# Score rows of five query groups by one transpose and a DRAM broadcast, in a two-layer graph attention kernel

## The edit

`spread_s` stays for groups 0 to 2 and for layer 1. For groups 3 to 7 VectorE puts the score columns of 20 tiles side by side (`far_col`), one TensorE transpose turns them, ScalarE copies the 20 rows out of PSUM (`far_rows`), a DMA stores them in DRAM, and one DMA for each group spreads a row of 512 to all 128 partitions of `s_row`. `other_queries` now works in steps 9 to 15 of group 0 and 10 to 22 of group 1 (`OTHERS_AT`; `T` is 32, `GT` is 4). The nodes come in two loads: tiles 4 to 11 once the adjacency of group 0 has landed, tiles 12 to 31 once that of group 1 has. `nodes_T` of groups 3 to 7 is not loaded.

```diff
@@ -61,7 +61,9 @@
     OWN_ROWS_AT, OWN_AT = 17, 19
     EXP_NEG_AT, LATER_EXP_NEG_AT = 28, 25
     WEIGHTS_AT, LATER_WEIGHTS_AT = 16, 14
-    OTHERS_AT = (5, 7, 9, 11, 13, 15, 17, 19, 21)
+    OTHERS_AT = (9, 12, 15, T + 10, T + 12, T + 13, T + 14, T + 16, T + 17, T + 18, T + 20, T + 21, T + 22)
+    NEAR = 3
+    TURN_ROWS_AT, KEEP_ROWS_AT = 0, 2
     ROWS_AT = (2, 7, 12)
     LATER_ROWS_AT = (T - 1, 4, 9)
     LAST_ACC_AT, LAST_DEN_AT = 2, 4
@@ -118,6 +120,9 @@
         nd8_col = sb("nd8_col", [P, 2, T], F32)
         s_col = sb("s_col", [P, T + GT], F32)
         s8_col = sb("s8_col", [P, GT], F32)
+        far_col = sb("far_col", [P, T - NEAR * GT], F32)
+        far_rows = sb("far_rows", [T - NEAR * GT, P], F32)
+        far_dram = nc.dram_tensor("far_rows_dram", (G - NEAR, B), F32, kind="Internal").ap()
         s_over = sb("s_over", [P, T + GT], F32)
         s_rest = sb("s_rest", [P, T + GT], F32)
         ends = sb("ends", [P, 2], F32)
@@ -155,6 +160,12 @@
         first_nodes_in = sem("first_nodes_in")
         nodes_in = sem("nodes_in")
         chunk_in = [[sem(f"chunk_in{s}_{c}") for c in range(CHUNKS)] for s in range(SLOTS)]
+        rest_nodes_in = sem("rest_nodes_in")
+        far_cols_made = sem("far_cols_made")
+        far_rows_turned = sem("far_rows_turned")
+        far_rows_kept = sem("far_rows_kept")
+        far_rows_out = sem("far_rows_out")
+        s_row_in = [sem(f"s_row_in{i}") for i in range(2)]
         nodes_T_in = [sem(f"nodes_T_in{i}") for i in range(2)]
         query_weights_done = sem("query_weights_done")
         query_weights_kept = sem("query_weights_kept")
@@ -248,10 +259,14 @@
             return 16 * ((n if n < G else OWN_GROUP) // SLOTS + 1)
 
         def s_use(n):
-            return 2 * n
+            return 2 * n if n < NEAR else G + NEAR
 
         def u_use(m):
-            return 2 * m + 1 if m < LAST else 2 * G + 2
+            return 2 * m + 1 if m < NEAR else m + NEAR if m < G else m + NEAR + 1
+
+        def far_loads(n):
+
+            return (n - NEAR) // 2 + 1
 
         def u_cells():
 
@@ -326,13 +341,23 @@
             sp.dma_start(values[0][:, :, :], entities).then_inc(values_in, 16)
             load_nodes_T(0)
             sp.dma_start(x[:, 0:GT, :], nodes[:, 0:GT, :]).then_inc(first_nodes_in, 16)
+
+            sp.wait_ge(chunk_in[0][CHUNKS - 1], 16)
+            sp.dma_start(x[:, GT:NEAR * GT, :], nodes[:, GT:NEAR * GT, :]).then_inc(nodes_in, 16)
             load_nodes_T(1)
-
-            sp.wait_ge(chunk_in[0][CHUNKS - 2], 16)
-            sp.dma_start(x[:, GT:T, :], nodes[:, GT:T, :]).then_inc(nodes_in, 16)
-            for g in range(2, G):
-                sp.wait_ge(rows_spread, s_use(g - 2) + 1)
-                load_nodes_T(g)
+            sp.wait_ge(rows_spread, s_use(0) + 1)
+            sp.wait_ge(chunk_in[1][CHUNKS - 1], 16)
+            load_nodes_T(2)
+            sp.dma_start(x[:, NEAR * GT:T, :], nodes[:, NEAR * GT:T, :]).then_inc(rest_nodes_in, 16)
+            sp.wait_ge(far_rows_kept, 1)
+            sp.dma_start(far_dram.rearrange("g (t p) -> (g t) p", p=P), far_rows[:, :]
+                         ).then_inc(far_rows_out, 16)
+            sp.wait_ge(far_rows_out, 16)
+            for n in range(NEAR, G):
+
+                sp.wait_ge(scored, first_step(n - 1))
+                sp.dma_start(s_row[:, n % 2, :], far_dram[n - NEAR:n - NEAR + 1, :].to_broadcast([P, B])
+                             ).then_inc(s_row_in[n % 2], 16)
 
             sp.wait_ge(normed, G + 1)
             sp.dma_start(out.rearrange("(p t) f -> p t f", t=GT),
@@ -573,6 +598,11 @@
                 else:
                     nc.scalar.activation(s_row[:, n % 2, :], row_bank(n)[:, :], ACT.Identity,
                                          bias=shift[:, 0:1]).then_inc(rows_kept, 1)
+
+            def keep_far_rows():
+                act.wait_ge(far_rows_turned, 1)
+                nc.scalar.copy(far_rows[:, :], row_bank(NEAR - 1)[0:far_rows.shape[0], 0:P]
+                               ).then_inc(far_rows_kept, 1)
 
             def keep_u(m):
 
@@ -682,8 +712,10 @@
                         keep_sums(den=FIRST)
                     if jt == SPLIT + 7:
                         keep_sum_T()
-                if n < G and jt == due(KEEP_S_AT, n):
+                if (n < NEAR - 1 or n == G - 1) and jt == due(KEEP_S_AT, n):
                     keep_s(n + 1)
+                if n == NEAR - 1 and jt == KEEP_ROWS_AT:
+                    keep_far_rows()
                 if n < G and jt == due(KEEP_U_AT, n):
                     keep_u(n + 1)
                 exp_step(k)
@@ -721,18 +753,22 @@
                 room = few_products.shape[1] // 2
                 dve.wait_ge(nodes_in, 16)
                 for first in range(GT, T, room):
+                    if first == NEAR * GT:
+                        dve.wait_ge(rest_nodes_in, 16)
                     tiles = slice(first, min(first + room, T))
-                    at = step(dve.tensor_tensor(few_products[:, 0:tiles.stop - first, :], x[:, tiles, :],
+                    here = few_products[:, room:room + tiles.stop - first, :]
+                    at = step(dve.tensor_tensor(here, x[:, tiles, :],
                                                 over(w_all[:, 0, QUERIES, :], tiles.stop - first),
                                                 ALU.mult))
                     yield
                     dve.wait_ge(dve_step, at)
-                    at = step(dve.tensor_reduce(s_col[:, tiles],
-                                                few_products[:, 0:tiles.stop - first, :],
-                                                AX.X, ALU.add))
+                    at = step(dve.tensor_reduce(s_col[:, tiles], here, AX.X, ALU.add))
                     yield
                     dve.wait_ge(dve_step, at)
-                offsets(0, slice(GT, T))
+                    offsets(0, tiles)
+                    yield
+                dve.tensor_scalar(far_col[:, :], s_col[:, NEAR * GT:T], (1 - SLOPE) * UNIT,
+                                  shift[:, 0:1], ALU.mult, ALU.add).then_inc(far_cols_made, 1)
                 yield
 
             def offsets(layer, tiles):
@@ -849,7 +885,10 @@
             def score_step(k):
                 n, jt = divmod(k, T)
                 if jt == 0:
-                    dve.wait_ge(rows_kept, s_use(n) + 1)
+                    if NEAR <= n < G:
+                        dve.wait_ge(s_row_in[n % 2], 16 * far_loads(n))
+                    else:
+                        dve.wait_ge(rows_kept, s_use(n) + 1)
                 if k == 0:
                     dve.wait_ge(cols0_made, 1)
                 if n == G and jt % GT == 0:
@@ -1241,6 +1280,9 @@
                 if k == first_step(1):
 
                     pe.wait_ge(sum_kept, 1)
+                if k == first_step(NEAR - 1):
+
+                    pe.wait_ge(far_rows_kept, 1)
                 if n == G and jt == (G - 1) * GT:
 
                     pe.wait_ge(normed, G)
@@ -1311,6 +1353,13 @@
                     pe.wait_ge(guard_read, n + 1)
                 pe.matmul(row_bank(n)[:, :], query_weights[h:h + HALF, :], nodes_T_sb[h:h + HALF, :],
                           start=True, stop=True).then_inc(rows_spread, 1)
+
+            def turn_far_rows():
+
+                pe.wait_ge(far_cols_made, 1)
+                pe.wait_ge(rows_kept, u_use(NEAR - 1) + 1)
+                pe.transpose(row_bank(NEAR - 1)[0:far_col.shape[1], 0:P], far_col[:, :], ident[:, :]
+                             ).then_inc(far_rows_turned, 1)
 
             def spread_own_s():
 
@@ -1362,8 +1411,10 @@
                     guard_sums(n + 1)
                 if n in LATE and jt == TURN_GUARD_AT:
                     turn_sums(guard_copy(n + 1))
-                if n < G - 1 and jt == due(S_AT, n):
+                if n < NEAR - 1 and jt == due(S_AT, n):
                     spread_s(n + 1)
+                if n == NEAR - 1 and jt == TURN_ROWS_AT:
+                    turn_far_rows()
                 if n == G - 1 and jt == due(S_AT, n):
                     spread_own_s()
```

## The computation

```python
# layer 0 (entity_embs: 4096 x 64)
scores = (x @ W @ a1)[:, None] + (entity_embs @ W @ a2)[None, :]
e = where(adj > 0, leaky_relu(scores, 0.2), -9e15)
h = elu(softmax(e, axis=1) @ entity_embs + x)
x = layernorm(x + h)
# layer 1
Wh = x @ W.T
e = where(adj > 0, leaky_relu((Wh @ a1)[:, None] + (Wh @ a2)[None, :], 0.2), -9e15)
x = layernorm(x + elu(softmax(e, axis=1) @ Wh))
```

## The kernel as it stood

| | before |
|---|---|
| time, median of 3 | 357.64 us (356.17 to 358.4) |
| profiled execution, its own time | 359.4 us, span 357.3 us |
| cores in that execution | 352.8 to 357.3 us, granted clock 0.948 to 0.954 |
| TensorE matmul busy | 308.4 us, 86% |
| VectorE busy | 281.7 us, 79% |
| ScalarE busy | 210.2 us, 59% |
| GpSimd busy | 173.5 us, 49% |
| chain that ended last | TensorE 50%, VectorE 21%, DMA 12%, issue 11% |
| TensorE waiting for adjacency DMA | 3 waits, 11.5 and 4.3 us by line |
| `spread_s` matmuls (L1312) | 16 of 701 ns mean, two to a group |
| VectorE, 8 tiles of `other_queries` (L725, L730) | 688 ns to multiply, 680 ns to sum |
| rest of the nodes, 896 KB in one load | 14.8 us from issue to landing |

### Its profile

One profiled execution on the slowest core, in us unless ns is written; L12 is line 12 of the kernel. 1 busy time (PEld: TensorE's weight loads), 2 busy tenths in 40 slices (PEclk: granted clock), 3 DMA queues, 4 the chain that ended last, 5 costly groups with the idle time before them and its releaser, 6 DMA issues.

```text
span 357.3 us, 5581 instructions; the slowest of 8 cores (352.8 to 357.3 us)
## 1 busy us (share of the span) xinstructions
PE 308.4 (86%) x1938; PEld 90.1 (25%) x1938; DVE 281.7 (79%) x541; ACT 210.2 (59%) x369; POOL 173.5 (49%) x250
## 2 busy tenths in 40 slices
PE   3251489599999999999999999999999998998990
PEld 2010122033232322222232222222222322422340
DVE  2781299078778789979988997998899899789815
ACT  0020166258767667767677686766767865676730
POOL 8860000011065546877576677746585685744001
PEclk9995569699999999999999999999999999999997
DMA  7999999999997998499599949940000000000000
GB/s 156 181 179 173 202 174 177 170 171 176 171 172 129 150 168 147 71 146 172 100 146 162 171 76 160 159 89 3 0 0 3 0 2 1 2 0 0 3 0 15
DMA packets 5995, 37.28 MB, mean 104 GB/s; under 512 B 720, under 2 KB 1104, under 8 KB 1744
## 3 DMA queue, kind: packets, MB, share of 16 engines
q0 software_dynamic: 4608, 33.56, 57.2%
q1 hardware_dynamic: 1360, 3.38, 3.6%
HBM read 70.35 MB, written 0.13 MB: 197 GB/s over the span
## 4 chain that ended last, share of the span: by engine, by line
PE 50%; DVE 21%; DMA 12%; issue 11%; POOL 2%; ACT 2%; another core or an unknown queue 1%; POOLq 0%; DVEq 0%; ACTq 0%
PE acc L1248 24%; DVE score L863 14%; PE sums L1261 11%; DMA edges<-in_adj_dram 8%; PE score L1230 7%; DMA x<-in_nodes_dram 4%; PE sums L1203 3%; PE acc L1221 2%; PE acc L1203 1%; ACT probs L557 1%; PE acc L1282 1%; DVE u_wide L840 1%; DVE heights L825 1%; PE acc L1312 1%
## 5 line engine op out<-in xcount | busy, mean ns | idle before, releaser
L863 DVE SCALAR_TENSOR_TENSOR score<-s_row,nd_col,edges 128x512 f32<-128x512 f32 x288 | 222.4, 817 | 33.3 <-ACT probs L557 30.3
L557 ACT ACTIVATE probs<-score,d_col 128x512 f32<-128x512 f32 x288 | 180.8, 689 | 84.6 <-PE score L1230 84.5
L1248 PE MATMUL acc<-probs,values 128*64 128x512 f32 x576 | 141.7, 611 | 0.0
L1261 PE MATMUL sums<-probs,den_ones 128*9 128x512 f32 x576 | 71.0, 606 | 0.0
L1230 PE MATMUL score<-u_rows,ones_b 32*128 32x512 bf16 x288 | 51.9, 393 | 7.4 <-DVE score L863 6.0
L1248 PEld LDWEIGHTS acc<-probs,values 128*64 128x64 f32 x576 | 35.3, 137 | 59.1 <-issue 46.9
L359 POOL DMA_DIRECT2D edges<-in_adj_dram x32 | 17.9, 569 | 56.2 <-DVE score L863 55.4
L1230 PEld LDWEIGHTS score<-u_rows,ones_b 32*128 32x128 bf16 x288 | 12.9, 91 | 86.2 <-DVE score L863 53.9
L1203 PE MATMUL sums<-edges,guard_weights 128*8 128x512 bf16 x192 | 13.2, 413 | 12.1 <-DMA edges<-in_adj_dram 11.5
L411 POOL TENSOR_TENSOR tmp_a<-value_sum,dens 128x256 f32<-128x256 f32 x7 | 6.9, 981 | 29.7 <-DVE dens L891 16.1
L1261 PEld LDWEIGHTS sums<-probs,den_ones 128*9 128x9 f32 x576 | 12.0, 91 | 30.0 <-issue 29.9
(11 more groups left out here) (204 smaller groups left out, 288.4 us busy)
## 6 DMA issues: line engine op xcount, KB each, us to landing
edges<-in_adj_dram POOLq DMA_DIRECT2D x32, 1024.0 KB, 26.0
values<-in_entities_dram SPq DMA_DIRECT2D x1, 1024.0 KB, 7.7
nodes_T_sb<-in_nodes_T_dram SPq DMA_DIRECT2D x8, 128.0 KB, 9.7
x<-in_nodes_dram SPq DMA_DIRECT2D x1, 896.0 KB, 14.8
x<-in_nodes_dram SPq DMA_DIRECT2D x1, 128.0 KB, 18.8
out_dram<-values SPq DMA_DIRECT2D x1, 128.0 KB, 1.8
w_sb<-n_weights_of_layers_dram SPq DMA_DIRECT2D x1, 98.0 KB, 2.0
```

The lines of the kernel that those rows point to most:

```text
L557: nc.scalar.activation(probs[:, k % PROBS, :], score[k % BANKS][:, :], ACT.Exp, bias=d_col[:, layer_of(n), jt:jt + 1], scale=BIG).then_inc ...
L863: dve.scalar_tensor_tensor(out=score[k % BANKS][:, :], in0=s_row[:, n % 2, :], scalar=nd8_col[:, layer_of(n), jt:jt + 1], in1=edges[:, edg ...
L1248: ins = pe.matmul(acc[m % 2][h:h + HALF, :], values[layer_of(n)][:, jt, :], probs[:, k % PROBS, :], start=k < first_step(m) + 2, stop=k >= ...
L1261: last = pe.matmul(sums[q * QUAD:q * QUAD + WINDOWS + 1, :], den_ones[:, :], probs[:, (b * QUADS + q) % PROBS, :], start=b * QUADS == firs ...
```

## Forecast, written ahead of the run

The prediction took DMA to bound the kernel until about 67 us, then TensorE, busy nearly without a gap. Gains of 4 us early and 4 us in the middle, less 1 us, made 7 us: 350.5 us, range 346.5 to 355 us.

## Timing with the edit

Run time went down by 0.57%.

| | before | changed |
|---|---|---|
| time, median of 20 | 356.89 us (356.17 to 359.24) | 354.33 us (353.56 to 358.69) |
| ratio | | 0.9943, 95% interval 0.9924 to 0.9963 |
| profiled execution, spans of the cores | 352.8 to 357.3 us | 349.1 to 351.8 us |
| TensorE matmul busy | 308.4 us | 304.9 us |
| VectorE busy | 281.7 us | 283.1 us |

The change makes the kernel about 2 us faster (0.57% by the ratio, 2.6 us between the medians), where 7 us were forecast. A second pair on another chip gave 356.65 and 354.29 us, ratio 0.9928 (0.9908 to 0.9949).

A forecast was written before the change was run, and what follows sets the result against it.

The forecast's parts named there:

- Early part: Up to the adjacency of group 1: 20 node tiles loaded behind it bring its last chunk forward 3.8 us; put at 4 us.
- TensorE's wait of 4.33 us: TensorE's sums over the adjacency of group 1, waiting for the last chunk; most of this wait was to go.
- slow counting: Quad of counts behind that wait, 3.60 us against 1.90 later; a shorter wait may spare part of the 1.7 us.
- Middle part: Groups 2 to 6 each lose a pair of spreading matmuls, 1.12 us on TensorE; 0.8 us of each counted, 4 us in all.
- counter-case: Group 1's column work costs 5 us, group 2's adjacency is 3.8 us late, the middle gains nothing: about 362 us; slower 0.06.
- The loss: VectorE's 5 us of columns in group 1 and ScalarE's wait for the transpose starting group 2: about 1 us lost.
- The next limit: Adjacency of group 2, in the strongest opposing case only: late by the 3.8 us of nodes loaded beside it.
- the late nodes: Nodes loaded behind the adjacency of group 1: they should land more than 5 us ahead of step 42.
- the store and the broadcasts: DMA of the new score rows: some 25 us before they are needed, so they cost nothing.

## Review

### Why the prediction was wrong: 2 us instead of 7

The forecast was 350.5 us, from 357.64: 4 us gained early by loading most of the nodes later, 4 us in the middle by fewer matmuls, 1 us lost. Measured were 354.33 us beside 356.89 us, ratio 0.9943. That this lies inside the range of 346.5 to 355 us is luck: the kernel before came out 0.75 us below the time that the forecast started from, and 0.75 us more would have been outside. The change itself is well under half of the one forecast.

**The main cause.** The change gains about 2 us because the adjacency of group 1 lands 2.8 to 4.1 us earlier. It does not gain more because VectorE, not TensorE, sets the length of groups 3 to 6: each of them lost 1.05 us of TensorE's work and kept its length to 0.01 us.

**What the gain hangs on.** The early landing reaches the end of the slowest core only together with something that the forecast gave no price: the change also drops the loads of the transposed nodes for groups 3 and 4, 128 KB each, which the kernel before issues while the adjacency streams in. With the nodes and their columns moved alone, the score rows still made by `spread_s` and those loads kept, the ratio to the kernel before was 0.9994; the same with the loads moved behind the adjacency of group 3, 0.9926. With the two loads put back into the changed kernel it was 1.0015, where the changed kernel has 0.9943 and 0.9928. With the new score rows alone, the nodes loaded as before, it was 0.9978. This holds for the slowest core, which is the time: with the loads kept, or put back, the median core still gained 1.3 and 1.55 us, against 2.6 us in the changed kernel. How the loads act is shown in part. With them kept, the adjacency of group 3 landed at 118.4 us instead of 114.1, on a chip on which the kernel before is 2.7 to 2.9 us slower than on the others; TensorE waited up to 3.45 us for it, and on the three cores with the longest waits its granted clock then fell to 0.50 to 0.52 and group 2 took 37.1 to 37.6 us. With them put back, it landed at 115.0 us, no later behind the adjacency of group 1 than in the changed kernel, and what makes the slowest core lose 2.4 us there stays open.

**Early part: right in size.** The forecast said that loading 20 tiles of nodes behind the adjacency of group 1 brings its last chunk some 3.8 us forward, and put 4 us on it. On the median core the chunk landed at 64.2 us before (second profile) and at 60.1 and 61.4 us after (two profiles), and group 1 started at 79.18 us before and at 74.71 and 75.41 us after. That most of TensorE's wait of 4.33 us for it would go did not hold on the slowest core, where 2.59 us were left; on the median core the wait was 2.5 us before and 1.2 and 0.9 us after. The hope that a shorter wait also spares slow counting behind it came true on most cores. In the two profiles of before, 11 of 16 cores had a granted clock of 0.50 to 0.64 over the 3.2 us that begin 1 us after the wait, near the lower of TensorE's two levels (1.2 and 2.4 GHz), and took 15.6 to 16.9 us from the landing to the first exponential of group 1; the other five had 1.00 and took 14.1 us. In the two profiles of the changed kernel 2 of 16 had 0.54 and took 15.7 us, one of them the slowest core of the first profile, and 14 had 1.00 and took 14.1 us. The length of the wait alone does not tell which: 1.76 us went with 0.54 on one core and 2.83 us with 1.00 on another.

**Middle part: wrong, and the main cause of the missing time.** The forecast counted 0.8 us for each of five groups, 4 us, since TensorE loses a pair of matmuls of 1.05 us and ScalarE had stood idle behind it. Groups 3 to 5 took 31.43 us before and 31.42 us after, group 6 32.20 and 32.21 us. With the new rows alone group 2 gained 0.33 us and the later groups nothing. VectorE's scores of these steps start at the same time within the group to 0.03 us before and after, though ScalarE's exponentials between them came up to 1.6 us earlier: TensorE got ahead and then stood still for VectorE, twice 0.4 us in a group where it was once. VectorE ends last there: in 8.6 us without a gap it writes seven score tiles and does 13 small operations of `guard` and the denominators between them. The test: with GpSimd's work beside it cut to a quarter, the small operations took 0.25 to 0.35 us instead of 0.57 to 0.75 us, the period of a group fell to 30.54 us before the change and to 29.49 us after it, so that the whole 1.05 us showed, and the change was worth 6.2 us. The step that failed is the forecast's reading that, with VectorE in the chain, 0.8 us of each pair would still come to the end; it was 0.33 us in one group and 0.01 us or less in the others. The forecast had named what happened, that VectorE ends last there and the middle part gains nothing, but only in its counter-case.

GpSimd's part in it fits what the Trainium skill states in "SBUF — State Buffer", section "SBUF: two separate sides": VectorE and GpSimd share a pair of ports to SBUF, and between a VectorE operation with two inputs in SBUF and a GpSimd operation that reads SBUF it is an exclusive lock, so that the one that comes second waits for the whole instruction of the other. The traces agree: the operation on `heights` that took 0.16 us in the opening, with GpSimd idle, took 0.69 us beside GpSimd's instructions of 0.7 to 1.3 us, and 0.27 us where these were cut; and each of the four slow small operations, all with two inputs in SBUF, ends within 0.1 us after the GpSimd instruction beside it.

**The loss: right in size.** The forecast took 1 us off for the column work in group 1 and the transpose. Group 1 went from 31.33 us to between 31.96 and 32.02 us in every kernel with GpSimd's whole work that has the columns there, and stayed at 31.32 us with the new rows alone. The transpose at the start of group 2 cost nothing that shows: without a wait for DMA group 2 takes 31.75 us with the columns made in group 1 and 31.76 us with all of them made in group 0.

**The next limit: missed.** The forecast weighed a late adjacency of group 2; it was that of group 3. The DMA engines move some 170 GB/s without a pause until it is in, and it landed at 114.1 us before and at 113.5 and 113.9 us after, hardly earlier, while TensorE came for it 4 us earlier. On the slowest core in the second profile of before it landed at 114.5 us, 2.6 us before the sums over it start and 4.0 us before they reach its last chunk; after the change TensorE waits over 0.5 us for it on 8 of 16 cores, up to 1.75 us, and group 2 takes up to 33.68 us instead of 31.75. That two small loads matter because the stream is at this limit is a reading of these numbers, not a test. Leaving out 524 KB of the late nodes, with the number of rows in the load kept, moved the landing by 0.6 us and the time not at all (ratio 0.9925 beside 0.9928).

The Trainium skill says in "DMA: Bandwidth & Descriptors", section "Queues, rings and completion order", that each DMA engine takes turns between the queues by whole packets. That would let a load in small rows cost the adjacency queue turns rather than bytes. The load of 4 tiles took 17.1 us to land and that of 20 tiles 18.2 us, which agrees, but the number of packets was not varied here, and this cause is argued, not shown.

**The sum, measured** on the median core from an execution of 356.87 us before to one of 352.82 us after: 3.8 us by the start of group 1 and 0.2 us in group 2, less 0.7 us in group 1, gives 3.3 us; the spans say 3.2 us (353.25 to 350.02). That pair, on two chips, is a favourable one: over all executions of the two kernels on one chip the median core gained 2.6 us (353.2 to 350.6) and the slowest, which is the time, 2.35 us (354.55 to 352.2). Of the 4.6 us that this leaves missing from the forecast's 7, the middle part is 3.7 us.

**Other steps.** The forecast let the store and the broadcasts land some 25 us ahead and cost nothing. On the slowest core the first broadcast landed at 132.65 us and its first use was at 137.79 us, 5 us ahead, and the others landed 28 us or more ahead, so the cost held and the room of the first did not. It let the late nodes land 5 us ahead of their use: it was 2 us there (80.66 us against 82.67 us) and 0.2 us on the tightest core, and group 1 took as long on every core, so it sufficed.

### What to carry to other kernels

Work taken off the busiest engine paid only where that engine ended last: look at whether the other engine's starts in the same steps would move, and if they are set by a chain of its own, count nothing. A stream that is saturated for long hands time gained at one of its stations back at the next, so compare, for each later station, when the data land and when they are wanted, and what small loads stand in between. One half of a change can be worth nothing alone and much with something that the other half drops; try each half before you explain the whole.

### What the runs showed of the hardware that was not expected

- VectorE operations on 4 or 16 elements in a partition took 0.16 to 0.23 us with GpSimd idle, 0.57 to 0.75 us beside GpSimd instructions of about 1 us, each ending within 0.1 us after the GpSimd instruction, and 0.25 to 0.35 us beside GpSimd instructions on a quarter of the data; one score tile took 1.30 us where others took 0.75 us. The waiting stands inside the reported duration, not in a gap before it.
- The loads of 128 KB in 64 rows for groups 3 and 4 took 8 to 14 us to land while the adjacency streamed in. A load of 640 KB in 128 rows took 18.2 us on the median core, one of 128 KB in 128 rows 17.1 us.
- After TensorE had waited 2.59 us for DMA until 61.72 us, its granted clock was 0.55 in the mean of the 3.2 us from 62.8 to 66.0 us, mostly at the lower of its two levels (1.2 and 2.4 GHz), and 16 count matmuls took 3.31 us; after a wait of 1.21 us on another core it was 1.00, and they took 1.91 us. On other cores a wait of 1.76 us was followed by 0.54 and one of 2.83 us by 1.00.
